# Reciprocal roots as exp(-0.5 ln(var + eps)) on ScalarE, with table sets loaded by hand

**Profiler page.** The page is one execution under the profiler, slowest core; times in us unless marked ns, Lnnn a source line. Parts: engine busy times, 40 slices in busy tenths (PEclk is TensorE's granted clock), DMA queues, the critical chain, the costliest instruction groups (busy, mean ns, idle before and its releaser), DMA issues.

```text
span 571.1 us, 9237 instructions
## 1 busy us (share of the span) xinstructions
PE 534.5 (94%) x3538; PEld 473.5 (83%) x3538; DVE 338.6 (59%) x843; ACT 228.5 (40%) x485; POOL 158.3 (28%) x122
## 2 busy tenths in 40 slices
PE   3999999999999999989879967999989999999996
PEld 2699999966999999757767656899776888888896
DVE  5946763565467635784568892045758555555563
ACT  1660003445400034574675558801665222223312
POOL 2407675400077707237132365010110000000000
PEclk9999999999999999979978988999999999999999
DMA  8100003000000033020000000000000000000002
GB/s 308 42 15 2 1 13 128 1 1 0 1 2 1 1 111 104 9 73 2 0 1 2 0 0 2 2 1 0 1 2 0 1 1 1 1 1 1 1 2 75
DMA packets 9052, 12.99 MB, mean 23 GB/s; under 512 B 2689, under 2 KB 6913, under 8 KB 8753
## 3 DMA queue, kind: packets, MB, share of 16 engines
q1 hardware_dynamic: 7248, 11.48, 6.0%
q10 hardware_dynamic: 1696, 0.72, 0.4%
q0 software_dynamic: 64, 0.20, 0.1%
HBM read 11.35 MB, written 1.05 MB: 22 GB/s over the span
## 4 chain that ended last, share of the span: by engine, by line
PE 87%; DVE 6%; ACT 4%; issue 1%; DMA 1%; ACTq 0%; SPq 0%; DVEq 0%
PE bank L605 19%; PE bank L958 10%; PE bank L697 7%; PE bank L699 7%; PE bank L698 7%; PE bank L568 4%; PE bank L574 3%; PE bank L668 3%; PE bank L898 3%; PE bank L642 3%; PE bank L932 3%; PE bank L552 2%; PE bank L618 2%; DVE X_tm L1616 2%; PE bank L593 2%; PE bank L682 1%
## 5 line engine op out<-in xcount | busy, mean ns | idle before, releaser
L432 POOL TENSOR_TENSOR ring<-band,pw 128x640 f32<-128x640 f32 x54 | 84.6, 1592 | 110.0 <-PE bank L605 93.1
L605 PE MATMUL bank<-ring,G 128*128 128x128 f32 x960 | 107.5, 275 | 0.0
L605 PEld LDWEIGHTS bank<-ring,G 128*128 128x128 f32 x960 | 107.4, 192 | 0.0
L1259 ACT ACTIVATE sil<-bank,b 128x512 f32<-128x512 f32 x64 | 43.6, 688 | 84.5 <-PE bank L699 84.4
L1733 DVE SCALAR_TENSOR_TENSOR act<-bank,b,sil 128x512 f32<-128x512 f32 x64 | 47.5, 750 | 33.9 <-ACT sil L1259 33.9
L432 DVE TENSOR_TENSOR ring<-band,pw 128x640 f32<-128x640 f32 x42 | 58.1, 1416 | 12.5 <-PE bank L605 12.5
L958 PEld LDWEIGHTS bank<-W,act 128*128 128x128 f32 x512 | 60.8, 192 | 2.6 <-issue 0.5
L958 PE MATMUL bank<-W,act 128*128 128x128 f32 x512 | 61.0, 275 | 0.0
L697 PE MATMUL bank<-xl,W1h 128*128 128x512 f32 x128 | 53.1, 415 | 0.0
L1743 DVE SCALAR_TENSOR_TENSOR X_tm<-bank,routing,X_tm 128x128 f32<-128x128 f32 x128 | 36.0, 344 | 28.0 <-PE bank L958 28.0
L698 PE MATMUL bank<-xh,W1l 128*128 128x512 f32 x128 | 50.6, 395 | 0.0
(11 more groups left out here) (230 smaller groups left out, 982.4 us busy)
## 6 DMA issues: line engine op xcount, KB each, us to landing
W1r<-in_W SPq DMA_DIRECT2D x8, 256.0 KB, 2.7
band<-in_band SPq DMA_DIRECT2D x4, 480.0 KB, 7.9
band<-in_band SPq DMA_DIRECT2D x1, 1920.0 KB, 7.4
W<-in_W SPq DMA_DIRECT2D x1, 1024.0 KB, 4.9
out<-fin SPq DMA_DIRECT2D x4, 256.0 KB, 2.2
x_in<-in_x SPq DMA_DIRECT2D x2, 256.0 KB, 3.8
x_in<-in_x ACTq DMA_DIRECT2D x2, 256.0 KB, 4.4
betw<-in_betw SPq DMA_DIRECT2D x1, 512.0 KB, 3.6
```

What stands on the lines that cost most here:

```text
L432: return eng.tensor_tensor(ring[:, (layer * NG + g) % RING].rearrange("p k (c w) -> p k c w", c=GC), band[:, g].unsqueeze(2).to_broadcast( ...
L605: ins = pe.matmul(p[:, i * P:(i + 1) * P], G[:, g, kh * B:kh * B + P], ring[:, (layer * NG + g) % RING, kh], start=(kh == 0), stop=(kh == ...
L1259: empties(act.activation(sil[:, n % 2, f], ps(key)[:], ACT.Silu, bias=b1[:, e, f:f + 1]), key)
```

**Old kernel.**

- time before, median of 3 (us): 572.6 (572.41 to 577.58)
- the profiled execution, its time (us): 572.88
- its span (us): 571.1
- granted TensorE clock, mean: 0.976
- instructions: 9237

**Computes.**

```python
def _gn(v, G=32, eps=1e-05):
    ...
    return ((g - m) / jnp.sqrt(s + eps)).reshape(v.shape)

def _ln_t(v, eps=1e-05):
    m = jnp.mean(v, axis=-1, keepdims=True)
    s = jnp.var(v, axis=-1, keepdims=True)
    return (v - m) / jnp.sqrt(s + eps)

x = x + _L0_conv_ref(_gn(x), ...)      # ends in a batch norm: bn_gamma / sqrt(bn_var + 1e-5)
x = _L1_conv_ref(x, ...)
t = _to_tokens(x)
t = t + _L2_attn_ref(_ln_t(t), ...)
t = t + _L2_ffn_ref(_ln_t(t), ...)
t = t + _L3_attn_ref(_ln_t(t), ...)
t = t + _L3_ffn_ref(_ln_t(t), ...)
x = _from_tokens(t, x)
```

**Modification.** The root and the reciprocal become one number from ScalarE: `Ln` with `eps` as its bias, then `Exp` of -0.5 times that, with a wait of the engine on its own first result between them. VectorE's reciprocals of the standard deviations go. A table set is loaded by an instruction of its own: set 6 (logarithm and exponential) at the start, set 18 (SiLU) ahead of the last stage, and set 6 again around each place in that stage that needs it. The calls of `load_table` on `Sqrt`, `Exp` and `Silu`, each an activation on a column, go.

```diff
+LOG_AND_EXP, SILU = 6, 18
...
+            def load_tables(number):
+                return act.add_instruction(mybir.InstLoadActFuncSet(name=nc.get_next_instruction_name(),
+                                                                    act_func_set_id=number))
+            logs = [0]
+            def inverse_root(dst, log, var, bias=0.0):
+                logs[0] += 1
+                act.activation(log, var, ACT.Ln, bias=bias).then_inc(logged, 1)
+                act.wait_ge(logged, logs[0])
+                return act.activation(dst, log, ACT.Exp, scale=-0.5)
+            load_tables(LOG_AND_EXP)
             act.wait_ge(gn_var, 1)
-            act.activation(sd[:, 0:B], gm[:, B:2 * B], ACT.Sqrt).then_inc(gn_std, 1)
+            inverse_root(rs[:, 0:B], sd[:, 0:B], gm[:, B:2 * B]).then_inc(gn_std, 1)
             act.wait_ge(bn_var, 1)
-            act.activation(bns[:, 1:2], bns[:, 0:1], ACT.Sqrt).then_inc(bn_std, 1)
+            inverse_root(bns[:, 2:3], bns[:, 1:2], bns[:, 0:1]).then_inc(bn_std, 1)
...
             def std(stage, s):
                 act.wait_ge(ln_var, stage * NS + s + 1)
-                act.activation(sd[:, TPS * s:TPS * s + TPS], mv[:, TPS * s:TPS * s + TPS, 1], ACT.Sqrt,
-                               bias=eps5[:]).then_inc(ln_std, 1)
+                tiles = slice(TPS * s, TPS * s + TPS)
+                inverse_root(rs[:, tiles], sd[:, tiles], mv[:, tiles, 1], eps5[:]).then_inc(ln_rstd, 1)
...
-            def load_table(function):
-                act.activation(unused[:], eps5[:], function)
...
                 if b == B:
-                    load_table(ACT.Sqrt)
                     std(1, 0)
...
             std(2, 2)
             std(2, 3)
-            load_table(ACT.Exp)
             normalise(2, 2)
...
             std(3, 2)
-            load_table(ACT.Silu)
+            load_tables(SILU)
...
                 if n == 1:
+                    load_tables(LOG_AND_EXP)
                     std(3, 3)
-                    load_table(ACT.Silu)
+                    load_tables(SILU)
                     normalise(3, 2)
...
                 if n == LAG - 2:
+                    load_tables(LOG_AND_EXP)
                     act.wait_ge(shifted, 2)
                     act.activation(sm[3][:], sm[2][:], ACT.Exp).then_inc(exped, 1)
-                    load_table(ACT.Silu)
+                    load_tables(SILU)
...
             dve.wait_ge(gn_std, 1)
-            settle(dve.reciprocal(rs[:, 0:B], sd[:, 0:B]))
...
             dve.wait_ge(bn_std, 1)
-            settle(dve.reciprocal(bns[:, 2:3], bns[:, 1:2]))
...
             def finish(stage, s):
-                dve.wait_ge(ln_std, stage * NS + s + 1)
-                settle(dve.reciprocal(rs[:, tiles], sd[:, tiles]))
+                dve.wait_ge(ln_rstd, stage * NS + s + 1)
```

More of the change, by code:

```diff
@@ L337, in build @@
         ln_var = sem("ln_var")
-        ln_std = sem("ln_std")
+        ln_rstd = sem("ln_rstd")
+        logged = sem("var_log")
         ln_scaled = sem("ln_scaled")
```

**After the run.** Run time went down by 0.6%.

| | before | changed |
|---|---|---|
| median (us) | 572.55 (571.31 to 577.58, 9 runs) | 569.32 (567.60 to 570.92, 9 runs) |
| ratio | | 0.994, interval 0.9916 to 0.9963 |
| the profiled execution, its time / its span (us) | 572.88 / 571.1 | 567.60 / 565.7 |
| mean granted clock of the profiled execution | 0.976 | 0.979 |
| table loads on ScalarE | 12 | 6 |

The changed kernel is faster by 0.6%, 3.2 us, where 0.6 us was predicted. The two profiled executions differ by 5.4 us, more than the medians, so not every difference between these two traces is the change's.

The account below looks back on a forecast made before the run. The prediction took TensorE to bound the kernel, busy for 94% of the span. Its terms, -1.2 us (stage 2), +0.4 (stage 1) and +0.2 (stage 3), summed to -0.6 us: 572.0 us, range 570.4 to 573.2.

Parts of the forecast that it names:

- That one load lies on the chain, for -1.2 us: Start of stage 2: load of 1.28 us and helper of 0.20 us go, 0.30 us is added: about -1.2 us.
- That removing the other loads is worth nothing, and that in stage 0 a reciprocal for an exponential is near zero: Most loads lie under TensorE products, worth nothing; in stage 0 and the group norm the swap is near zero.
- That the logarithm and the exponential each last as long as the root: Start of stage 2: the root of 0.30 us becomes two activations, each taken to last as long.
- That stage 1 loses 0.4 us: Start of stage 1: two roots each gain 0.30 us, the second loses a reciprocal of 0.19 us: about +0.4 us.
- That stage 3 loses 0.1 us twice: Start of stage 3: behind each root a 0.20 us helper goes and a 0.30 us exponential comes: +0.1 us each.
- That the change acts only on the chain's own roots and loads: Starts of stages 1 to 3: the change can act only where TensorE stands still for a layer norm.
- That the strongest way to end slower is a hop exposed at all 18 roots: Logarithm-to-exponential hop at nearly all 18 roots: 5.5 us against 1.5 us, giving 576.6 us; slower by over 1%: chance 0.03.

Follow-up runs that it names:

- a second comparison: The unmodified changed kernel measured once more, on one chip with two other kernels, against the kernel before: 569.00 us (12 runs) against 572.92 us, ratio 0.9901.

**Why the prediction missed.**

The forecast was 572.0 us, 0.6 us faster, with a range of 570.4 to 573.2. The changed kernel took 569.3 us against 572.55 before, and 569.0 against 572.9 in a second comparison: faster by 3.2 and 3.9 us.

The main cause is at the start of the third layer norm (stage 2), and has two parts. The first is the table load of 1.28 us that stood between the last root and the normalising: from the last variance to the normalising it was 1.81 us before and 0.54 us after, 1.27 us gained. With this one load put back into the changed kernel, the stretch from the weighed expert parts to the last normalising grew from 18.79 to 20.09 us. The second is 0.9 us of VectorE standing behind GpSimd. Before, four normalisings of VectorE took 3.06 us, held twice by GpSimd's sums; in the changed kernel they took 2.08 us, held once. Together the stretch went from 21.00 to 18.79 us, 2.2 us.

In stage 0 a second place adds 1.4 us where TensorE runs at full speed. There two things held the normalising of segment 2 up to nearly the same moment: the load of the exponential's table, and a shift of VectorE that waited behind GpSimd because a reciprocal of 0.14 us stood ahead of it. The change takes both away. From the end of the convolutions to the first normalising of stage 1 the changed kernel took 42.46 us at a granted clock of 1.00, and 43.87 us with all six loads put back, at 1.00 as well; with VectorE's reciprocals put back and no load it was 44.21 us, at 0.96, and the shift took 2.23 us in place of 0.25. At a mean clock of 0.92 it took 43.89 us, and the kernel before 43.88 us: TensorE set the pace and the load did not matter.

Point by point:

- **That one load lies on the chain, for -1.2 us.** Right: 1.27 us. With all six loads put back the stretch was 20.09 us, the same as with one.
- **That removing the other loads is worth nothing, and that in stage 0 a reciprocal for an exponential is near zero.** Wrong for stage 0, where the two together are worth 1.4 us at full speed. The trace before had a granted clock of 0.50 for the 4 us about that load, and had neither on its chain.
- **That the logarithm and the exponential each last as long as the root.** The logarithm did, with 0.31 us; the exponential took 0.20 us, a third less.
- **That stage 1 loses 0.4 us.** It lost 0.24 us at the first normalising and gained 0.07 us at the second.
- **That stage 3 loses 0.1 us twice.** 0.04 us was measured from statistics to normalising, 3.17 us for 3.13.
- **That the change acts only on the chain's own roots and loads.** This is the step that failed at the main cause, and it cost 0.9 us. The sum priced what was removed from the chain, and did not ask what the second activations on ScalarE would delay. Between the second and the third segment's roots ScalarE weighs the last parts, for which GpSimd waits. With two activations for each root, GpSimd's gap between two sums grew from 0.52 to 0.97 us, and VectorE's last three normalisings, 0.85 us of work, fit into it. In the kernel before, with the load moved and a second, useless activation behind each root of the stage, the normalisings took 2.05 us, and the stretch 18.80 us against 19.47 us with the load moved alone. In the kernel before with GpSimd held until VectorE was through, the stretch was 20.10 us against 21.00. The reciprocals had no part in this: in the changed kernel with the reciprocals put back on VectorE it was 18.81 us, and the whole took 568.55 us, no more than the changed kernel.
- **That the strongest way to end slower is a hop exposed at all 18 roots.** It was not: the hop cost 0.24 us at the start of stage 1 and 0.04 us at the start of stage 3, and ahead of stage 2 its delay was a gain.

VectorE's first normalising ended to 0.03 us with GpSimd's pair of sums in both traces: 331.58 and 329.95 us. The Trainium skill, SBUF — State Buffer, "SBUF: two separate sides", says that a pair of ports shared by VectorE and GpSimd is an exclusive lock, taken for the whole instruction by whichever starts first, GpSimd's or one of VectorE's in a two-port mode or with two inputs in SBUF, and that the other "fully blocks". By that rule a few tenths of a microsecond decide whether an instruction waits a whole GpSimd sum; the traces agree, with 1.27 to 1.3 us for such a sum.

Stage 2's 2.2 us and stage 0's 0 to 1.4 us give 2.2 to 3.6 us, against medians of 3.2 and 3.9 us. In what share of the executions stage 0's part is gained is open, as only profiled ones show the clock by stretches. Two more differences between the first two traces are as large. One is the start, and not the change's: the group norm's eight outputs took 3.90 us before and 2.92 us in the changed kernel, but 3.91 us in the changed kernel with one load back, and the work from the group means to the first output took 1.30 and 1.29 us. The other is the clock behind the wait of stage 2, 0.72 of full speed for 6 us before and 1.00 after, worth 1.6 us up to the next batch of products (25.64 and 24.00 us). The prediction had no term for it. The two traces in which it fell there had the longest waits of TensorE, 4.02 and 3.33 us, and the seven in which it held had 0.89 to 2.56 us; in the kernel before with only the load moved the wait was 2.56 us and the clock 1.00. So the shorter wait is a likely cause, but not a shown one: at the start of stage 3, after the same wait of 3.54 us, the changed kernel had 1.00 in one execution and 0.53 in another. Its share in the medians is open. With one load put back ahead of the last normalising of stage 2 the median rose by 2.6 us, of which its trace shows 1.3 us; the rest of it stays open.

The Trainium skill, ScalarE: Activation LUTs, "What ACT_TABLE_LOAD costs", puts a table load at about 1283 ns and a switch at about 2.66 us with a drain of 1380 ns. The load's 1283 ns agree in every trace. The drain does not show: in the kernel before the root ends at 342.65, the load runs from 342.66 to 343.94 and the next activation starts at 343.95 us. By the Trainium skill's switch the term would have been -2.66 + 0.30, an estimate of -2.4 us; the measured 1.27 us decides.

**What to carry to other kernels.**

An instruction off the chain of one trace can be on it in the next, if the engine that hid it ran at a lower clock: look at the granted clock of the stretch before writing its removal off. Price a removed instruction only where the chain of waits has it, but then follow every engine whose order the change shifts by some tenths of a microsecond to the instruction that waits for it. Where VectorE's copies and normalisings run beside GpSimd's tensor work, look at their durations: one that lasts three times its usual time and ends with GpSimd's instruction was held, and a shorter or later GpSimd instruction is worth more than a faster VectorE one. Where two things hold an instruction to nearly the same moment, taking away one shows nothing; remove both before calling either free. A table load that is only moved lands in front of somebody else, while two functions from one set take it away.

**What the runs showed of the hardware.**

- A load of 1.28 us was hidden where TensorE had half speed for 4 us, and cost 1.4 us where it had full speed and nothing else held the same normalising.
- A VectorE instruction that takes 0.25 us beside GpSimd took 2.2 us when a reciprocal of 0.14 us stood ahead of it, as GpSimd's instruction of 2.35 us had begun by then.
- After the same wait of 3.54 us of TensorE, two executions of one kernel were granted 1.00 and 0.53 of full speed in the next 6 us.
- Holding another engine's work back can be a gain: second activations on ScalarE, by which GpSimd's gap grew from 0.51 to 0.98 us, took 0.67 us out of the stretch of stage 2 in the kernel before with its load moved.
- Traces differ at their start by when two transfers land. The changed kernel with one load back had its input in as early as others (a transfer of 4.19 us), but GpSimd's first build began at 12.31 us, and the eight outputs took 3.91 us; with all six loads back it began at 13.14 us and they took 2.92 us.
- An exponential and a logarithm of 8 columns took 0.21 us each, of 4 columns with `eps` by pointer 0.30 us and without it 0.20 us. A logarithm and an exponential took 0.54 us up to the normalising, with no table load between them.
